# Two tiles of a whitening kernel multiplied as 32 by 32 blocks on sixteen array positions

**Profile.** The page is one execution under the profiler, slowest core; times in us unless marked ns, Lnnn a source line. Parts: engine busy times, 40 slices in busy tenths (PEclk is TensorE's granted clock), DMA queues, the critical chain, the costliest instruction groups (busy, mean ns, idle before and its releaser), DMA issues.

```text
span 726.1 us, 12382 instructions
## 1 busy us (share of the span) xinstructions
PE 581.2 (80%) x4721; PEld 425.6 (59%) x4721; DVE 423.0 (58%) x506; ACT 384.4 (53%) x852; POOL 0.7 (0%) x6
## 2 busy tenths in 40 slices
PE   0487687878677989999999999999899999898200
PEld 0477677878677988556566656665555555554000
DVE  5888989999889986544444444444434444343100
ACT  5888888889889960444444444443333333332100
POOL 0000000000000000000000000000000000000000
PEclk9999999999999999999999999999999999999755
DMA  8999999999999999699999999999999999999997
GB/s 333 410 407 408 410 409 410 409 410 410 410 410 390 373 405 382 228 420 429 429 429 428 430 428 430 429 427 430 429 431 427 429 429 431 429 430 426 431 406 286
DMA packets 63758, 296.00 MB, mean 408 GB/s; under 512 B 6312, under 2 KB 16624, under 8 KB 49392
## 3 DMA queue, kind: packets, MB, share of 16 engines
q1 hardware_dynamic: 55296, 205.54, 70.4%
q10 hardware_dynamic: 8432, 90.05, 29.2%
HBM read 192.81 MB, written 102.76 MB: 407 GB/s over the span
## 4 chain that ended last, share of the span: by engine, by line
PE 35%; DMA 27%; SPq 23%; issue 3%; DVE 2%; ACT 2%; ACTq 0%; DVEq 0%
PE ps L839 26%; SPq L339 19%; DMA out_dram<-tiles 17%; DMA tiles<-in_x_dram 5%; DMA chunks<-in_x_dram 5%; SPq L363 4%; PE ps L914 3%; PE ps L901 2%; PE ps L829 2%; PE ps L777 2%; DVE tiles L563 1%; ACT tiles L434 1%; ACT tiles L419 1%; ACT tiles L439 0%; DVE tiles L572 0%
## 5 line engine op out<-in xcount | busy, mean ns | idle before, releaser
L777 PE MATMUL ps<-tiles 128*128 128x128 f16 x3136 | 191.3, 227 | 66.0 <-DVE tiles L563 64.6
L777 PEld LDWEIGHTS ps<-tiles 128*128 128x128 f16 x3136 | 188.7, 102 | 69.3 <-issue 68.3
L563 DVE TENSOR_TENSOR tiles<-chunks,tiles 128x3136 f16<-128x3136 f32 x56 | 191.7, 3423 | 21.1 <-ACT tiles L419 20.9
L419 ACT ACTIVATE tiles<-chunks 128x784 f16<-128x784 f32 x224 | 189.1, 846 | 25.7 <-DMA chunks<-in_x_dram 19.2
L839 PE MATMUL ps<-tiles,weights 128*128 128x448 f32 x448 | 174.1, 540 | 0.0
L839 PE MATMUL ps<-tiles,small 128*128 128x448 f32 x336 | 132.6, 546 | 17.5 <-DMA tiles<-in_x_dram 17.5
L468 ACT ACTIVATE tiles<-ps,bias 128x448 f32<-128x448 f32 x112 | 70.9, 634 | 118.5 <-PE ps L839 110.8
L839 PEld LDWEIGHTS ps<-tiles,weights 128*128 128x128 f32 x448 | 82.7, 190 | 71.5 <-issue 70.8
L738 DVE TENSOR_SCALAR tiles<-ps,bias 128x448 f32<-128x448 f32 x112 | 76.6, 684 | 78.5 <-PE ps L839 78.5
L468 ACT ACTIVATE tiles<-ps,small 128x448 f32<-128x448 f32 x84 | 53.3, 634 | 109.1 <-PE ps L839 109.1
L839 PEld LDWEIGHTS ps<-tiles,small 128*128 128x128 f32 x336 | 61.9, 190 | 76.0 <-issue 53.5
(11 more groups left out here) (114 smaller groups left out, 88.9 us busy)
## 6 DMA issues: line engine op xcount, KB each, us to landing
chunks<-in_x_dram SPq DMA_DIRECT2D x248, 392.0 KB, 11.8
tiles<-in_x_dram SPq DMA_DIRECT2D x56, 1568.0 KB, 13.0
out_dram<-tiles ACTq DMA_DIRECT2D x56, 1568.0 KB, 33.0
out_dram<-chunks SPq DMA_DIRECT2D x8, 1568.0 KB, 26.4
chunks<-in_x_dram SPq DMA_DIRECT2D x4, 464.0 KB, 9.3
chunks<-in_x_dram SPq DMA_DIRECT2D x4, 320.0 KB, 6.5
small<-in_L_conv_w_guide_dram ACTq DMA_DIRECT2D x1, 64.0 KB
small<-in_L_conv_w_fuse_dram ACTq DMA_DIRECT2D x1, 64.0 KB
```

The source lines that it names most:

```text
L419: nc.scalar.activation(hi[s][:, c], chunk_kw[:, slot, c % CH], ACT.Identity, accum_out=sums[:, bass.ds(i * (2 * GS) + (s * GS + c), 1)]).t ...
L563: nc.vector.tensor_tensor(lo[s][:, c:c + LO_C], chunk_kw[:, slot, u * LO_C:(u + 1) * LO_C], hi[s][:, c:c + LO_C], ALU.subtract).then_inc(l ...
L777: last = nc.tensor.matmul(cov[s], parts[:, s, k, :], parts[:, s, k, :], start=(k == 0), stop=(k == JB - 1))
```

**Old kernel.**

- profiled execution, its own time: 727.93 us
- its span: 726.1 us
- TensorE busy: 581.2 us (80%)
- VectorE busy: 423.0 us (58%)
- ScalarE busy: 384.4 us (53%)
- transfers: 296.00 MB, mean 408 GB/s
- whitening products (L839): 784 instructions, two per piece
- eviction by ScalarE (L468), 128 x 448: 634 ns each
- eviction by VectorE (L738), 128 x 448: 684 ns each

**Task.**

```python
T = jnp.transpose(x - m, (1, 0, 2, 3)).reshape(16, 16, -1)
f_cov = jnp.einsum('gin,gjn->gij', T, T) / N
L = jnp.linalg.cholesky(0.999 * f_cov + 0.001 * eye)
x = whitened = einsum('gij,gjn->gin', inverse(L), T)   # back in (B, C, H, W)
y = jnp.mean(x, axis=(2, 3))
y = relu6(jnp.einsum('rc,bc->br', w_guide, y))
y = jnp.einsum('cr,br->bc', w_fuse, y)
y = relu6((y - bn_mean) * inv_std * bn_gamma + bn_beta)
out = x + y[:, :, None, None]
```

**Change tried.** Tiles 0 and 1 (`CORNER = 2`) are multiplied in eight pieces of 392 columns (`TW`), and each piece as four products of 32 x 32 weights (a block diagonal of 16-channel groups needs no more). Block i of rows goes to block (i - t) mod 4 of output partitions in piece t, so that the four pieces of one half tile use all 16 pairs of row block and column block. The results lie turned by t quarters of the partitions, in the columns of one picture quarter; the bias is turned likewise by three small products with a doubled identity, and the store of such a tile, now issued by the SP queue, is seven transfers. No piece of tile 0 stands ahead of the bias any more; four idle products (`keep_clock(GAP)`, twice two) stand there instead. Other tiles are as before.

```diff
+    CORNER = 2
+    BLOCK = P // Q
+    TW = J // 2
+    GAP = 2
...
+        def first_piece(n):
+            return n * 2 * Q if n < CORNER else CORNER * 2 * Q + (n - CORNER) * PIECES
+        def corner_columns(half, t):
+            return t * J + half * TW
...
         def stored(n):
-            return 16 * (n // TS + 1)
+            return 16 * (n // TS + 1 + (2 * Q - 2 if n % TS < CORNER else 0))
...
+            def store_corner(n):
+                sp.wait_ge(act_taken, even_pieces(n + 1))
+                sp.wait_ge(dve_taken, odd_pieces(n + 1))
+                for t in range(Q):
+                    for p0, p1, c0 in ((0, P - t * BLOCK, t * BLOCK), (P - t * BLOCK, P, 0)):
+                        if p1 > p0:
+                            sp.dma_start(out_pix[n, c0:c0 + p1 - p0, t * J:(t + 1) * J],
+                                         tile_at[p0:p1, n % TS, t * J:(t + 1) * J]).then_inc(tile_stored[n % TS], 16)
...
+            def take_corner(n):
+                for half in range(2):
+                    for t in range(0, Q, 2):
+                        piece = first_piece(n) + half * Q + t
+                        if t > 0 and n == 0:
+                            act.wait_ge(turned_bias_copied, 1)
+                        act.wait_ge(piece_ready, piece + 1)
+                        f = corner_columns(half, t)
+                        nc.scalar.activation(tile_at[:, n % TS, f:f + TW], ps[:, piece % TB, 0:TW],
+                                             ACT.Identity, bias=corner_bias(n, t)).then_inc(act_taken, 1)
...
+            def whiten_corner(n, half):
+                for t in range(Q):
+                    piece = first_piece(n) + half * Q + t
+                    wait_for_bank(piece)
+                    f = corner_columns(half, t)
+                    for i in range(Q):
+                        j, rows = (i - t) % Q, slice(i * BLOCK, (i + 1) * BLOCK)
+                        last = nc.tensor.matmul(ps[j * BLOCK:(j + 1) * BLOCK, piece % TB, 0:TW], weights[rows, 0, rows],
+                                                tile_at[rows, n % TS, f:f + TW], start=True, stop=True)
+                    last.then_inc(piece_ready, 1)
...
-            pe.wait_ge(tile_landed[0], landed(0))
-            whiten_pieces(0, 0, 1)
+            keep_clock(GAP)
             pe.wait_ge(pooled_copied, 1)
...
-            whiten_pieces(0, 1, 2)
+            keep_clock(GAP)
             pe.wait_ge(hidden_copied, 1)
...
-            whiten_pieces(0, 2, PIECES)
+            pe.wait_ge(tile_landed[0], landed(0))
+            whiten_corner(0, 0)
+            pe.wait_ge(ident_twice_ready, 2)
+            pe.wait_ge(bias_ready, 1)
+            for t in range(1, Q):
+                last = nc.tensor.matmul(at_turned_bias[:, (t - 1) * CORNER:t * CORNER],
+                                        ident_twice.rearrange("p a b -> p (a b)")[:, t * BLOCK:t * BLOCK + P],
+                                        bias[:, 0, 0:CORNER], start=True, stop=True)
+            last.then_inc(turned_bias_ready, 1)
+            whiten_corner(0, 1)
```

More of the change, by code:

```diff
@@ L195, in whiten_and_gate @@
         minus_mean = kept_bias[:, 0, HALVES:2 * HALVES]
+        turned_bias = kept_bias[:, 1, 0:(Q - 1) * CORNER]
+        ident_twice = spread_pixels[:, :, :]
         pivot_inv = kept_bias[0:G, 0, 2 * HALVES:2 * HALVES + 1]
@@ L214, in whiten_and_gate @@
         at_hidden = ps[0:R, POOLED, 96:96 + B]
+        at_turned_bias = ps[:, POOLED, 128:128 + (Q - 1) * CORNER]
         at_gate = ps[:, GATE[0]:GATE[-1] + 1, 0:B]
@@ L263, in whiten_and_gate @@
         gate_ready = sem("gate_ready")
+        ident_twice_ready = sem("ident_twice_ready")
+        turned_bias_ready = sem("turned_bias_ready")
+        turned_bias_copied = sem("turned_bias_copied")
         kept_spread = sem("kept_spread")
@@ L304, in accumulated @@
             return part_sums[:, part_index(g, e) - g - 1, :]
+        def first_piece(n):
+            return n * 2 * Q if n < CORNER else CORNER * 2 * Q + (n - CORNER) * PIECES
         def even_pieces(n):
-            return (n * PIECES + 1) // 2
+            return (first_piece(n) + 1) // 2
         def odd_pieces(n):
-            return n * PIECES // 2
+            return first_piece(n) // 2
+        def corner_columns(half, t):
+            return t * J + half * TW
         def landed(n):
@@ L318, in stored, with corner_bias @@
         def stored(n):
-            return 16 * (n // TS + 1)
+            return 16 * (n // TS + 1 + (2 * Q - 2 if n % TS < CORNER else 0))
+        def corner_bias(n, t):
+            if t == 0:
+                return bias[:, 0, n:n + 1]
+            return turned_bias[:, (t - 1) * CORNER + n:(t - 1) * CORNER + n + 1]
         def tile_bias(n):
@@ L373, in _ @@
                 load_tile(n)
+            def store_corner(n):
[6 more added lines that the diff above has]
+                                         tile_at[p0:p1, n % TS, t * J:(t + 1) * J]).then_inc(tile_stored[n % TS], 16)
+            for n in range(CORNER):
+                store_corner(n)
             for n in range(T - TS):
@@ L456, in _ @@
                                      bias=minus_mean[:, h:h + 1]).then_inc(centred_ready, 1)
+            for h in range(2):
+                nc.scalar.activation(ident_twice[:, h, :], ident[:, :], ACT.Copy).then_inc(ident_twice_ready, 1)
             act.wait_ge(pivots_ready, 1)
             nc.scalar.activation(root, pivots, ACT.Sqrt).then_inc(root_ready, 1)
+            def take_corner(n):
[8 more added lines that the diff above has]
+                                             ACT.Identity, bias=corner_bias(n, t)).then_inc(act_taken, 1)
             def take_tile(n):
@@ L464, in take_tile @@
                 for k in range(PIECES):
-                    piece = n * PIECES + k
+                    piece = first_piece(n) + k
                     if piece % 2 == 0:
@@ L487, in _ @@
             act.wait_ge(bias_ready, 1)
-            for n in range(T):
+            for n in range(CORNER):
+                take_corner(n)
+            for n in range(CORNER, T):
                 take_tile(n)
@@ L699, in _, with take_corner @@
             dve.wait_ge(bias_ready, 1)
+            def take_corner(n):
+                for half in range(2):
+                    for t in range(1, Q, 2):
+                        piece = first_piece(n) + half * Q + t
+                        dve.wait_ge(piece_ready, piece + 1)
+                        f = corner_columns(half, t)
+                        nc.vector.tensor_scalar(tile_at[:, n % TS, f:f + TW], ps[:, piece % TB, 0:TW],
+                                                corner_bias(n, t), None, ALU.add).then_inc(dve_taken, 1)
             def spread_kept_weights():
@@ L721, in take_kept_bias @@
                 dve.wait_ge(bias_turned, 1)
+                dve.wait_ge(act_taken, even_pieces(CORNER))
                 step(nc.vector.tensor_copy(kept_bias[:, :, :].rearrange("p h c -> p (h c)"), at_kept_bias),
@@ L749, in take_quad @@
                         ALU.add).then_inc(quad_taken, 1)
-            for n in range(T):
+            dve.wait_ge(turned_bias_ready, 1)
+            step(nc.vector.tensor_copy(turned_bias, at_turned_bias))
+            dve.sem_inc(turned_bias_copied, 1)
+            for n in range(CORNER):
+                take_corner(n)
+            for n in range(CORNER, T):
                 take_tile(n)
@@ L829, in keep_clock, with wait_for_bank @@
                     nc.tensor.matmul(ps[:, SPARE, 0:P], ident[:, :], ident[:, :], start=True, stop=True)
+            def wait_for_bank(piece):
+                if piece >= TB and piece % 2 == 0:
+                    pe.wait_ge(act_taken, piece // 2 + 1 - TB // 2)
+                elif piece >= TB:
+                    pe.wait_ge(dve_taken, piece // 2 + 1 - TB // 2)
+            def whiten_corner(n, half):
+                for t in range(Q):
+                    piece = first_piece(n) + half * Q + t
+                    wait_for_bank(piece)
+                    f = corner_columns(half, t)
+                    for i in range(Q):
[3 more added lines that the diff above has]
+                    last.then_inc(piece_ready, 1)
             def whiten_pieces(n, k0, k1):
                 for k in range(k0, k1):
[L833 to L838, removed]
+                    piece = first_piece(n) + k
+                    wait_for_bank(piece)
                     nc.tensor.matmul(ps[:, piece % TB, 0:PW], tile_weights[kind_of(n)],
@@ L917, in whiten_quad @@
                 last.then_inc(quad_whitened, 1)
-            for n in range(T):
-                if n > 0:
-                    whiten_tile(n)
+            for n in range(1, CORNER):
+                pe.wait_ge(tile_landed[n % TS], landed(n))
+                for half in range(2):
+                    whiten_corner(n, half)
+            for n in range(CORNER, T):
+                whiten_tile(n)
                 if n == 2:
```

**Estimate beforehand.** Transfers were taken to bound the kernel, starved until the first stores: lost time falls from 7.9 to about 4.6 us, 3.3 us gained, less 0.3 us for turned stores, net 3.0 us; likeliest 724.7 us, range 723.3 to 735.

**Outcome.** New time over old: 1.0037, so close to no change.

The change made the kernel slower: 730.65 us, the median of 16 runs (729.28 to 735.06), against 728.14 us for the kernel before in runs beside it. The ratio is 1.0037, with a 95% interval of 1.0025 to 1.0049; the forecast was 724.7 us.

A forecast was written before the change was run, and what follows sets the result against it.

The forecast's parts named there:

- What bounds the kernel: From 290 us: transfers set the end at 429 GB/s; starved until stores begin, they lose 7.9 us.
- Blocks side by side: Tiles 0 and 1: all sixteen positions stream together, so evictions, eight per tile, bind instead of products at 5.4 us a tile.
- strict order: Rival, tiles 0 and 1: second halves hold back later blocks, 10.5 us a tile, end near 734 us; slower overall 0.41.
- The price of the stores: Turned stores of tiles 0 and 1: quarter-size rows at 410 against 429 GB/s cost 0.3 us for 3.2 MB.
- An earlier first store: After the bias: first store near 293.6 us instead of 295.07, second near 296.8 instead of 300.44, closing their pause.
- A shorter gate chain: Before the bias: taking the early pieces out of the gate chain gives about 0.7 us.
- The size of the gain without the stores: Around the bias and first stores: lost time falls from 7.9 to about 4.6 us, 3.3 us gained.
- the turned bias and the bank waits: Between the bias and the first stores: together they cost about 1 us.

**Why the prediction was wrong.**

The forecast was a gain of 3.0 us; the change lost 2.5 us. The main cause is the way in which the two tiles are stored: fourteen transfers, twelve of which take only 32, 64 or 96 neighbouring rows of the 128. Put alone into the kernel before, with no product changed, stores cut in the same way made it slower, 731.79 us and a ratio of 1.0036 (1.0019 to 1.0054), as much as the whole change (1.0037). With them replaced by four transfers of 128 rows per tile, rows just as short, the change took 727.37 us, ratio 0.9991 (0.9978 to 1.0004). Besides, the gain that was to pay for them was itself put too high. Point by point:

- **What bounds the kernel.** The prediction said that the transfers set the end, and that what they starve between the bias and the first stores is lost. Right: between the change and its variant with four transfers per tile, 1.38 MB less moved in 290 to 322 us, 3.2 us at 429 GB/s, came out as spans 3.1 us apart.
- **Blocks side by side.** It held all sixteen blocks streaming together to be likelier than strict order with each block's second instruction holding back the rest, which would have taken 10.5 us per tile. Right: sixteen blocks, half a tile, took 0.94 us. The Trainium skill, "TensorE: Matmul & The Clock Gate", Part 3, reports 10.6 times the rate for sixteen blocks; from this trace, sixteen times the 0.67 us estimated for a lone block of two instructions (two times 0.38 us, what one of 448 columns took, scaled to 392) over 0.94 us gives about 11, and the two agree.
- **The price of the stores, the step that failed.** They were priced at 0.3 us, by the rate of the first stage's loads with rows of the same length (410 against 429 GB/s). But length wasn't what mattered. (Each of those loads filled only 32 rows, but every fourth of the 128.) In 297 to 304 us the change moved 295 GB/s at a busy share of 0.93; with four transfers of 128 rows per tile, rows of the same length, it was 385 GB/s at 0.99. The term measures about 3 us. Two things cost. One is the number: the queue spent 0.70 us on each transfer in the change, and many small ones don't feed the engines even where they span all rows. With both tiles stored in sixteen transfers, 64 rows each, every second row of the 128, the change's kernel took 729.86 us, ratio 1.0015 (1.0004 to 1.0027), at a busy share of 0.73 and 282 GB/s, and 436.5 us from the bias to the end against 434.1 with the four transfers per tile. The other is neighbouring rows: the same sixteen transfers of rows 0 to 63 and 64 to 127 took 733.38 us, ratio 1.0065 (1.0042 to 1.0088), and moved 265 GB/s at a busy share of 0.92. Their profiles are 3.5 us apart from the bias to the end. About 2.3 us of this are estimated to come from a stretch at half clock that only the second had, and about 1.2 us from the rows. The Trainium skill, "SBUF — State Buffer", section "Door 1: The DMA port swizzle", says that the rate depends on how many of 16 ports a transfer's partitions reach, and that 0 to 63 reach only eight, as 0 to 31 do. The transfers of neighbouring rows and those of every second row agree with it in direction (288 against 386 GB/s for a full busy share); its halving of the rate isn't seen, with several transfers in flight. How the 3 us divide between the two in the change itself wasn't isolated.
- **The later loads.** The prediction missed that the loads of the next tiles stand behind the stores in the same queue: the first was issued at 305.73 us instead of 300.26. Yet with one transfer per tile it went out at 300.35 and with four at 303.02, and the spans counted from the bias were 433.9 and 434.1 us. Up to 303 us it cost next to nothing in these profiles; what the step from 303 to 305.73 us costs wasn't isolated.
- **An earlier first store.** It was put at 293.6 us. In the profile it was issued at 295.93 us, 4.39 us after the bias, where it was 4.13 us before. The turned bias, a detour through TensorE and VectorE, took 1.39 us, and VectorE's four evictions with their bank waits 2.8 us: what the faster products and the smaller pieces saved, the detour ate up. Only the second tile gained: with one transfer per tile from the SP queue its store was issued at about 294.50 + 3.56 - 0.34 = 297.7 us, 7.6 us after the bias, against 9.5 us (300.44 - 290.94) before.
- **A shorter gate chain.** Taking the early pieces out was to give 0.7 us. From the start of the masked weights to the end of the bias it was 290.94 - 286.74 = 4.20 us before and 291.54 - 287.97 = 3.57 us after: 0.63 us, right. But the weights started 1.23 us later in the change's profile, behind products of the first stage that ran at a clock of 0.66 in 257 to 262 us; with four transfers per tile they started 1.05 us later at a clock of 1.00.
- **The size of the gain without the stores.** 3.3 us were forecast. By profiles counted from the bias it was 435.2 - 433.9 = 1.3 us with one transfer and 435.2 - 434.1 = 1.1 us with four, and 0.6 us of gate chain ahead of it. By medians, three kernels with the new products and full-height stores had ratios of 0.9992, 0.9998 and 0.9991, each with an interval that holds 1. So by the profiles the products alone are worth little more than half of what I expected, and by the medians their gain can't be told from none. The forecast had the first store 3.4 us after the bias (293.6 - 290.24, the bias of before less the 0.7 us of the gate chain) and it came at 4.4 us, both in the change and with one transfer per tile from the SP queue. This 1.0 us is most of the 1.3 to 1.5 us missing behind the bias (3.3 - 0.7 - 1.3 or 1.1): the turned bias and the bank waits, put at about 1 us, cost VectorE 1.39 + 0.45 = 1.8 us. Why the medians show still less stays open. The profile that gave 433.9 was the fastest of its ten runs, and two of the six profiles with the new products had a stretch at half clock that none with the wide products had; how many runs had it isn't known.

**What to carry to other kernels.**

A faster computation that leaves its result in another layout has to be priced with the transfers that take the layout away: how many there are, and how many partitions each spans, not only how long their rows are. Where a store must be split, split it into few transfers by columns and let each span all 128 partitions. Interleaved rows are the second choice: in sixteen transfers they still cost 0.15%. Read the busy share of the DMA engines beside their rate. A low share with a low rate says that transfers are issued too late or too slowly. A high share with a low rate is a reason to look at their shape, but not a proof: full-height loads running almost alone had 226 GB/s at 0.93 for two microseconds. Put the suspected transfers alone into the kernel before, and take them alone out of the new one.

**What the runs showed of the hardware.**

- Rows of 3136 bytes stored at 385 GB/s when each transfer had 128 rows, at a busy share of the DMA engines of 0.99, and at 265 to 295 GB/s when all or most transfers took 32 to 96 neighbouring rows, at 0.92 to 0.93. Sixteen transfers of every second row moved 282 GB/s at a share of only 0.73.
- Sixteen f32 blocks of 32 by 32 with 392 columns, two instructions each, took 0.94 us at a granted clock of 1.00, the upper level of 2.4 GHz, and 1.61 us at 0.50.
- In two of the six profiles with the new products the granted clock fell to 0.50 (1.2 GHz) before the bias, after a row of idle products and the small products of the gate chain, and stayed there through tile 0. These are the profiles of one transfer per tile from ScalarE's queue and of the contiguous halves; in the first, tile 0 was stored at 298.18 us, 6.3 us after the bias at 291.84, against 4.4 us at a clock of 1.00. The two profiles with wide products had 1.00 there. Eight profiles are too few to say whether the missing wide products bring it on.
